# All phases at once by a table of steps, chunks of 2, 4, 4, 4, 2 tiles, and an fp32 down product with G stationary

## The edit

The lags are replaced by a table AT, which gives for every operation the step of each tile, pair, chunk or unit. Each engine issues its operations in the order of these steps. The chunks of the experts become 2, 4, 4, 4 and 2 tiles, the layout groups of QM pairs of tiles, and the routing has a round for each chunk. Each use of PSUM is put on one bank, and waits for the use before it on that bank. x and the context come in already turned (copies of the inputs in transposed layout); the norm's mean is taken out through a centred Wq, and its scale is applied in the rotation. The down product is plain fp32, with a tile of G as the stationary operand and the weights moving, so that its output needs no turn; its bias is a row of the product with the router's weights. The split of G into high and low parts is gone, and GpSimd weights the units. The residual of attention is added by VectorE. Both maxima of a tile are one reduction.

```diff
+CHUNKS = (2, 4, 4, 4, 2)
...
-LAG = {
...
+AT = {
+    "project": (60, 67, 92, 114, 166, 176, 199, 246, 303, 383, 426, 515, 574, 629, 770, 837),
...
+    "up1": (544, 697, 708, 721, 732, 746, 872, 888, 910, 935, 958, 975, 1015, 1040, 1057, 1082, 1195, 1231, 1247,
+        1264, 1289, 1333, 1358, 1377, 1395, 1416, 1508, 1541, 1570, 1609, 1633, 1652, 1676, 1715, 1738, 1756, 1772,
+        1791, 1807, 1830, 1857, 1867, 1879, 1890, 1903),
...
+        LOOK = {what: {} for what in AT}
+        for what, steps in AT.items():
+            for i, s in enumerate(steps):
+                LOOK[what].setdefault(s, []).append(i)
+        def at(s, what):
+            return LOOK[what].get(s, [])
+        USES = (("maxima0", "m", lambda i: 2), ("maxima1", "m", lambda i: 3), ("turn_m", "t", lambda i: 3),
+                ("scores0", "s0", lambda i: 2), ("scores1", "s1", lambda i: 3), ("project", "a", project_bank),
+                ("logits", "l", lambda i: 0), ("turn_stacks", "k", stack_bank), ("turn_x2", "x", lambda i: 1),
+                ("turn_c", "c", lambda i: 1), ("values", "v", out_bank), ("turn_y", "y", out_bank),
+                ("project_out", "o", out_bank), ("up1", "h1", lambda u: 5), ("up3", "h3", lambda u: 6))
+        turns = {b: [] for b in range(8)}
...
+            for what, kind, of in USES:
+                for i in at(s, what):
+                    turns[of(i)].append((kind, i))
+            for u in at(s, "down"):
+                if unit(u)[1] == JE:
+                    turns[7].append(("Y", unit(u)[0]))
+        BEFORE = {}
+        for b in range(8):
+            for k in range(1, len(turns[b])):
+                BEFORE[(b, turns[b][k])] = turns[b][k - 1]
...
-            def lo_g(u):
-                pool.wait_ge(gh_ready, u + 1)
-                if u >= 2:
-                    pool.wait_ge(Y_part, u - 1)
-                g_.tensor_tensor(Gl[:, u % 2], G32[:, u % 2], Gh[:, u % 3].bitcast(F32), ALU.subtract) \
-                  .then_inc(gl_ready, 1)
+            def weigh(u):
+                n, j = unit(u)
+                v = expert(u)
+                pool.wait_ge(U_ready, u + 1)
+                pool.wait_ge(spread_done[v % WR], 16 * (P // I) * (v // WR + 1))
+                if u >= GR:
+                    pool.wait_ge(Y_part, u - GR + 1)
+                w = width(n)
+                g_.tensor_tensor(Gs[:, u % GR, 0:w], W[:, v % WR, 0:w], U[:, u % UR, 0:w], ALU.mult) \
+                  .then_inc(G_ready, 1)
...
-                dst = G32 if j == JE else U
-                v_.scalar_tensor_tensor(out=dst[:, u % 2], in0=bank(pair_of(u)[0] + 1),
-                                        scalar=pb[:, B_B3 + j:B_B3 + j + 1], in1=sil[:, u % 2],
-                                        op0=ALU.add, op1=ALU.mult).then_inc(U_ready, 1)
-                if j < JE:
-                    dve.wait_ge(U_ready, u + 1)
-                    v = n * JE + j
-                    dve.wait_ge(spread_done[v % WR], 16 * (P // I) * (v // WR + 1))
-                    v_.tensor_tensor(G32[:, u % 2], W[:, v % WR], U[:, u % 2], ALU.mult).then_inc(G_ready, 1)
+                if j == JE and u >= GR:
+                    dve.wait_ge(Y_part, u - GR + 1)
+                if j < JE and u >= UR and unit(u - UR)[1] < JE:
+                    dve.wait_ge(G_ready, expert(u - UR) + 1)
+                dst = Gs[:, u % GR, 0:w] if j == JE else U[:, u % UR, 0:w]
+                v_.scalar_tensor_tensor(out=dst, in0=bank(6)[:, 0:w], scalar=pb[:, B_B3 + j:B_B3 + j + 1],
+                                        in1=sil[:, u % 2, 0:w], op0=ALU.add, op1=ALU.mult).then_inc(U_ready, 1)
...
+            def stats2_(i):
+                dve.wait_ge(wo_done, i + 1)
+                v_.tensor_tensor(xs[:, i], bank(out_bank(i))[:, TURN:TURN + P], xs[:, i], ALU.add) \
+                  .then_inc(x1_ready, 1)
                 dve.wait_ge(x1_ready, i + 1)
...
+            def find_max(i):
...
+                dst = mx[:, p % 2].rearrange("p (r s m) -> p m s r", r=2, s=NS)[:, tl * BT:tl * BT + BT]
+                v_.tensor_reduce(dst, ps[:, 2:2 + BT].rearrange("p b (s r k) -> p b s r k", s=NS, r=2), X, ALU.max) \
+                  .then_inc(mx_ready, 1)
...
+            def bank_free(b, kind, i):
+                if (b, (kind, i)) in BEFORE:
+                    for s, count in read(*BEFORE[(b, (kind, i))]):
+                        pe.wait_ge(s, count)
+            pe.wait_ge(loaded_a, 16)
+            t_.matmul(bank(0)[:, 0:C], ctr, wq, start=True, stop=True).then_inc(wq_done, 1)
...
-                t_.transpose(bank(i % 2)[:, 0:P], xh[:, i % 2], ident)
-                t_.transpose(bank(i % 2)[:, P:2 * P], cs[:, i % (CR * TG)], ident).then_inc(T_done, 1)
...
+                t_.matmul(bank(b)[:, C:3 * C], cT[:, n % CR, c], wkv, start=True, stop=True)
+                t_.matmul(bank(b)[:, 0:C], xT[:, n % CR, c], wqc[:], start=True, stop=True).then_inc(qkv_done, 1)
...
+            def up1(u):
+                n, j = unit(u)
+                bank_free(5, "h1", u)
+                if j == JE:
+                    pe.wait_ge(x2l_ready, FIRST[n] + CHUNKS[n])
+                if u == 0:
+                    pe.wait_ge(wl_ready, 2)
+                split(bank(5)[:, 0:width(n)], 0, j, n).then_inc(H1_done, 1)
+            def up3(u):
+                n, j = unit(u)
+                bank_free(6, "h3", u)
+                split(bank(6)[:, 0:width(n)], 1, j, n).then_inc(H3_done, 1)
+            def down(u):
+                n, j = unit(u)
+                if j == JE:
+                    bank_free(7, "Y", n)
+                    pe.wait_ge(U_ready, u + 1)
+                    if n == 0:
+                        pe.wait_ge(loaded_w[2], 16)
+                        pe.wait_ge(loaded_k, 16)
                 else:
...
-            def down(u):
-                n, j = unit(u)
-                pe.wait_ge(gl_ready, u + 1)
...
+                    pe.wait_ge(G_ready, expert(u) + 1)
                 if j == 0:
                     pe.wait_ge(cT_ready, n + 1)
-                split(bank(6 + n % 2), 2, j, Gh[:, u % 3], Gl[:, u % 2],
-                      start=j == JE, stop=j == JE - 1) \
-                    .then_inc(Y_part, 1)
-                if j == 0:
-                    if n == 0:
-                        pe.wait_ge(loaded_k, 16)
-                    t_.matmul(bank(6 + n % 2), b2[:], c32[:, n % 2], start=False, stop=False)
...
+                for t in range(CHUNKS[n]):
+                    c = slice(P * t, P * t + P)
+                    last = t_.matmul(bank(7)[:, c], Gs[:, u % GR, c], wd[:, P * j:P * j + P],
+                                     start=j == JE and t == 0,
+                                     stop=j == JE - 1 and t == CHUNKS[n] - 1)
+                    if j == 0:
+                        last = t_.matmul(bank(7)[:, c], c32[:, n % 2, c], b2[:], start=False, stop=False)
+                last.then_inc(Y_part, 1)
```

More of the change, by code:

```diff
@@ L47 @@
 MROW = 3 * D
-TG = 4
-G = T // TG
+QG = 2
+NQ = T // QG
 NP = H // 2
@@ L101, in program @@
-def program(nc, x, ctx_in, pack_a, pack_b, pack_k, w1, w3, w2, out):
+CHUNKS = (2, 4, 4, 4, 2)
+NC = len(CHUNKS)
+FIRST = [sum(CHUNKS[:n]) for n in range(NC)]
+CHUNK_OF = [n for n in range(NC) for _ in range(CHUNKS[n])]
+LAST = [FIRST[n] + CHUNKS[n] - 1 for n in range(NC)]
+RT = max(CHUNKS)
+QR = 4
+SR = 4
+VR = 8
+CR = 2
+RB = 3
+RE = 3
+P3 = 3
+PHR = 3
+PLR = 2
+X2R = 2
+WR = 3
+GR = 3
+UR = 2
+K1 = 33
+ROUTE_STEPS = 28
+A_CTR, A_WQ, A_WK, A_WV = 0, 128, 256, 384
+A_N = 512
+R_COS, R_SIN, R_ID = 0, 256, 512
@@ L102, in program, with project_bank, stack_bank, out_bank @@
+STEPS = 1 + max(max(v) for v in AT.values())
+def project_bank(i):
+    return 7 if i < 8 and i % 2 else 0
+def stack_bank(i):
+    return 6 if i < 4 and i % 2 else 1
+def out_bank(i):
+    return 5 if i < 0 and i % 2 else 4
+def program(nc, x, xt_in, ct_in, pack_a, pack_r, pack_b, pack_k, w1, w3, w2, out):
     with ExitStack() as st:
@@ L134, in program @@
         x2f = sb("x2f", [P, RB, P])
[L136 to L143, removed]
+        P32 = sb("P32", [P, P3, 1024])
+        Ph = sb("Ph", [P, PHR, 1024], F16)
+        Pl = sb("Pl", [P, PLR, 1024], F16)
+        stk = sb("stk", [P, SR, 2, NS, QG * P], F16)
+        QM = sb("QM", [P, QR, NS * QG * BT, HQ, S], F16)
+        rt = sb("rt", [P, 2, 2, 2 * C])
+        rs = sb("rs", [P, RE, 2 * C])
+        ex = sb("ex", [P, RE, 2 * NS * P], F16)
+        c32 = sb("c32", [K1, 2, CH])
         lgs = sb("lgs", [P, T, E])
@@ L149, in program @@
         cc = sb("cc", [P, T, E])
[L152 to L163, removed]
         sil = sb("sil", [P, 2, CH])
[L165 to L168, removed]
         W = sb("W", [P, WR, CH])
-        yo = sb("yo", [P, 2, CH])
-        ob = sb("ob", [P, 2, CH])
+        late = sb("late", [P, (GR + UR) * CH])
+        wraw = [late[:, n * J * P:(n + 1) * J * P] for n in range(2)]
+        Gs = late[:, 0:GR * CH].rearrange("p (s m) -> p s m", s=GR)
```

(214 more changed lines are left out.)

861 lines of the change are left out of this document (335 added, 526 removed), and 3 rows, old and new, of the table AT.

## What the kernel has to compute

```python
x = x + xattn(layernorm(x), ctx, ctx, Wq, Wk, Wv, Wo)   # 16 heads of 8, rotary q and k
x = x + ffn(layernorm(x))
# ffn:
scores = softmax(xf @ gate_w.T); biased = scores + gate_b
keep   = best 2 of 4 groups by the sum of each group's top 2
idx    = top 2 of the kept experts; weights = scores at idx
h1 = einsum('td,edi->tei', xf, We1) + be1                # 16 experts of 64, all computed
h3 = einsum('td,edi->tei', xf, We3) + be3
yo = einsum('tei,eid->ted', silu(h1) * h3, We2) + be2
y  = sum over e of combine[t, e] * yo[t, e]              # combine is 0 off the chosen two
z  = silu(xf @ ws1 + bs1) * (xf @ ws3 + bs3) @ ws2 + bs2 # the shared expert
return y + z
```

## Where the time went without the edit

| | before |
|---|---|
| median of 3 runs | 234.56 us (232.77 to 234.63) |
| the profiled execution: time, span | 233.9 us, 232.1 us |
| TensorE busy | 181.4 us (78%) |
| VectorE busy | 173.2 us (75%) |
| ScalarE busy | 158.8 us (68%) |
| GpSimd busy | 149.4 us (64%) |
| chain that ended last, by engine | TensorE 32%, VectorE 27%, GpSimd 18%, issue 8%, DMA 6%, ScalarE 4% |
| mean granted TensorE clock | 0.898 |

### Profiler output for the unedited kernel

How to read it: one execution, slowest core, us unless ns; L and a number is a source line. 1 busy time by engine, 2 the same in 40 slices (tenths; PEclk the granted TensorE clock), 3 DMA queues, 4 the chain that set the end, 5 groups by cost and what they waited for, 6 DMA issues and landing times.

```text
span 232.1 us, 4679 instructions
## 1 busy us (share of the span) xinstructions
PE 181.4 (78%) x1504; PEld 138.4 (60%) x1504; DVE 173.2 (75%) x453; ACT 158.8 (68%) x318; POOL 149.4 (64%) x183
## 2 busy tenths in 40 slices
PE   0667655967696997868777979974799999999952
PEld 0545534846465766646676756853567868885831
DVE  4699999997697895446987795999868567746831
ACT  8897999795697799998525934672456665646531
POOL 1747579978099799999964365452475656647570
PEclk9997999797999799796555779999999999999997
DMA  6940150505015000000000233304041272145401
GB/s 209 346 177 1 47 82 12 88 10 89 4 20 77 4 4 3 3 3 0 1 6 0 88 99 93 90 7 137 22 138 69 64 214 90 54 140 156 150 8 45
DMA packets 29768, 16.54 MB, mean 71 GB/s; under 512 B 18784, under 2 KB 25072, under 8 KB 29744
## 3 DMA queue, kind: packets, MB, share of 16 engines
q1 hardware_dynamic: 29744, 16.25, 25.7%
HBM read 12.90 MB, written 1.18 MB: 61 GB/s over the span
## 4 chain that ended last, share of the span: by engine, by line
PE 32%; DVE 27%; POOL 18%; issue 8%; DMA 6%; ACT 4%; SPq 2%; POOLq 1%; DVEq 0%; ACTq 0%
PE ps L1158 7%; POOL shared L514 6%; PE ps L1159 6%; PE ps L1160 6%; DVE G L956 3%; DVE mx L826 3%; POOL Gl L539 3%; POOL rs L470 3%; PE ps L1082 2%; DVE U L949 2%; PE ps L1204 2%; PE ps L1056 2%; DVE yt L844 2%; POOL rstd L521 1%; DMA QM<-stq 1%
## 5 line engine op out<-in xcount | busy, mean ns | idle before, releaser
L539 POOL TENSOR_TENSOR Gl<-G,Gh 128x512 fp32r<-128x512 f32 x36 | 51.9, 1447 | 41.7 <-ACT Gh L697 37.3
L514 POOL TENSOR_TENSOR shared<-shared 128x1024 f16<-128x1024 f32 x16 | 34.0, 2129 | 8.2 <-ACT shared L642 8.1
L697 ACT CAST Gh<-G 128x512 fp32r<-128x512 f32 x36 | 22.2, 618 | 23.5 <-DVE G L956 19.5
L949 DVE SCALAR_TENSOR_TENSOR U<-ps,pb,sil 128x512 f32<-128x512 f32 x32 | 23.8, 745 | 17.1 <-POOL Gl L539 13.3
L685 ACT ACTIVATE sil<-ps,pb 128x512 f32<-128x512 f32 x36 | 24.7, 687 | 17.3 <-PE ps L1160 15.0
L956 DVE TENSOR_TENSOR G<-W,U 128x512 f32<-128x512 f32 x32 | 30.2, 945 | 4.1 <-DMA W<-c_rows 2.9
L826 DVE TENSOR_REDUCE mx<-ps 128x8 f32<-128x512 f32 x32 | 20.9, 689 | 6.0 <-PE ps L1056 5.7
L634 ACT ACTIVATE shared<-ps 128x512 f32<-128x512 f32 x32 | 17.7, 593 | 4.6 <-PE ps L1082 3.2
L1158 PE MATMUL ps<-x2h,w3h 128*128 128x512 f32 x36 | 14.7, 407 | 5.5 <-DVE U L949 3.9
L470 POOL TENSOR_TENSOR rs<-rt 128x256 f32<-128x256 f32 x16 | 11.6, 727 | 10.4 <-DVE rt L791 10.2
L1158 PE MATMUL ps<-Gh,w2h 128*128 128x512 f32 x36 | 15.0, 417 | 2.8 <-POOL Gl L539 2.8
(11 more groups left out here) (130 smaller groups left out, 559.8 us busy)
## 6 DMA issues: line engine op xcount, KB each, us to landing
W<-c_rows SPq DMA_DIRECT2D x64, 128.0 KB, 2.9
QM<-stq SPq DMA_DIRECT2D x16, 128.0 KB, 3.7
shared<-in_w SPq DMA_DIRECT2D x3, 576.0 KB, 6.5
xs<-in_x SPq DMA_DIRECT2D x4, 256.0 KB, 5.9
cs<-in_ctx SPq DMA_DIRECT2D x4, 256.0 KB, 4.2
out<-ob SPq DMA_DIRECT2D x4, 256.0 KB, 3.0
pa<-in_a SPq DMA_DIRECT2D x1, 512.0 KB, 4.8
QM<-mneg SPq DMA_DIRECT2D x16, 4.0 KB, 1.8
```

The source lines that it names most:

```text
L514: g_.tensor_tensor(Pl[:, i % 2], P32[:, i % 2], Ph[:, i % RP], ALU.subtract).then_inc(pl_ready, 1)
L539: g_.tensor_tensor(Gl[:, u % 2], G32[:, u % 2], Gh[:, u % 3].bitcast(F32), ALU.subtract) \
L697: a_.copy(Gh[:, u % 3], G32[:, u % 2]).then_inc(gh_ready, 1)
L949: v_.scalar_tensor_tensor(out=dst[:, u % 2], in0=bank(pair_of(u)[0] + 1), scalar=pb[:, B_B3 + j:B_B3 + j + 1], in1=sil[:, u % 2], op0=ALU. ...
```

## A guess before measuring

The prediction took TensorE's own sum to set the end: 185 us, plus about 8 us until the first data is rotated, 4 us for the last store and 11 us of waits between, gives 208 us, range 195 to 226 us.

## Measured

The edit cost 5.3% of the run time.

| | before | after |
|---|---|---|
| median | 234.38 us (232.77 to 234.63, 4 runs) | 246.52 us (244.64 to 248.3, 4 runs) |
| ratio | 1 | 1.0532, 95% interval 1.0429 to 1.0635 |
| span of the profiled execution | 232.1 us | 246.4 us |
| TensorE busy, and idle (span less busy) | 181.4, 50.7 us | 194.7, 51.7 us |
| VectorE, ScalarE, GpSimd busy | 173.2, 158.8, 149.4 us | 172.4, 131.5, 137.8 us |

The change makes the kernel 5.3% slower. ScalarE and GpSimd lost 27 and 12 us of work, VectorE kept its sum, TensorE's grew by 13 us, and TensorE's idle time is what it was. Each kernel runs in a faster or a slower state; the ratios and their intervals take only the executions in the faster one, the medians take all.

The account below looks back on a forecast made before the run.

Parts of the forecast that it names:

- Little of that idle time should remain: Whole kernel: starting a small first chunk's expert work early removes most of TensorE's about 51 us idle time.
- the 8 us for the start: Start of the kernel: TensorE waits about 8 us until the first data is rotated.
- VectorE was taken as a sum, and as a light one: VectorE over the kernel: loses 30.2 us, gains perhaps 16 us from routing rounds, residual adds and rotations, so about 160 us.
- TensorE's sum: TensorE over the kernel: +32 us for the down product and bias, 21 us gone elsewhere; 192 us by rows, taken as 185.
- the granted clock would rise: TensorE: 185 us taken instead of 192 us, since part of the rows ran below the full clock (mean 0.898).
- The other side: Whole kernel: in-order queues keep stalling, 192 us of TensorE plus 51 us idle gives 243 us; slower by over 1% 0.10.
- Unloading engines: GpSimd gives up 51.9 us and takes about 46 us of weighting, VectorE falls to about 160 us; TensorE sets the end.
- the forecast: Whole kernel 208 us, with TensorE at 185 us and its waits about 8, 4 and 11 us.

## Looking back

### Why the prediction was wrong

**The main cause: VectorE waits for GpSimd in the routing.** The kernel after takes 246.5 us. With the two-input operations of its routing replaced by one-input ones of the same size, order and waits (the choice of experts is then left out), it takes 227.8 us, 3.1% faster than the kernel before. So 18.7 us, more than all of the 12.1 us by which it is slower, hang on small operations that stand still: one that takes 0.23 us alone took 1.81 us beside GpSimd's 2.14 us subtraction, and ended 0.1 us after it. Of the routing's 150 instructions, 24 took over 0.1 us longer than the shortest of their line and shape, and all 24 ended within 0.1 us after the end of a GpSimd instruction; 21.7 of the routing's 53.8 us were above its shortest forms, against 4.6 of 27.6 us in the three rounds before, where 10 instructions were lengthened in this way. With GpSimd's two long instructions cut into pieces of 256 columns and nothing else changed, no routing operation takes over 0.78 us, and the kernel takes 239.5 us. The granted clock is not the cause: at a mean clock of 0.885 the kernel after took 247.6 us, at 0.886 the one with one-input routing took 227.2 us and the kernel before 233.6 us.

The Trainium skill has this rule, in "SBUF — State Buffer", section "Who interferes with whom": a VectorE instruction with two SBUF inputs, or in a 2-port mode, and a GpSimd instruction that reads SBUF lock one pair of ports for a whole instruction, whichever began first, while `tensor_reduce` does not contend on trn2. By that section the trace agrees: reductions took 0.20 to 0.21 us in the mean through all of it, the division of y, with one of its inputs in PSUM, 0.22 us in the mean of 64, and the waits end with GpSimd's instruction.

**"Little of that idle time should remain" was the step that failed.** The prediction counted TensorE's idle time as 8 us at the start, 4 at the end and 11 between, 23 us in all. It stayed at 51.7 us, as large as before. Of it 15.2 us hang on the waits of the routing: without them 36.5 us are left. Of these 36.5 us, 21.4 us lie in the first 60 us, where TensorE works 38.6 us; in the kernel before it works 36.9 us there, so 23.1 us are idle. So the early attention phase is hardly denser than before. The first product for the maxima starts at 21.4 us, when the first layout transfer has landed; the 8 us for the start were taken from the first data alone.

**VectorE was taken as a sum, and as a light one.** It was put at 160 us and measured 172.4 us. The routing alone grew by 25.3 us (53.8 less 28.5, with the copies of the logits in both), where 16 us had been allowed for all additions together. But the sum did not set the time: without any routing the kernel takes 225.9 us, hardly less than the 227.8 us with 30.2 us of unblocked routing. What counted was a blocked operation at the head of an in-order queue, which holds up what stands behind it, and TensorE with it: TensorE's waits for the division of y fell from 10.4 to 0.2 us with the one-input routing.

**TensorE's sum came out near by luck: its terms were rows, and rows overlap.** The prediction added and subtracted rows, got 192 us and took 185 us; it was 194.7 us. All rows of TensorE in the kernel before come to 291 us, within 181.4 us of busy time. What the change took away (the three passes of the down product, the old bias product, the turns and the identity product) is 69.3 us by its rows, but filled 53.7 us with overlaps counted once, and in only 34.6 us of these did nothing else run on TensorE. What came, the fp32 down product and its bias, was priced at 80 us, from a product of that shape at 0.5 us; its rows are 45.3 + 7.8 = 53.1 us, 27 us less, and it was alone on TensorE for 40.5 us. So the price and the savings were both too large. The rest of TensorE's work grew from 146.8 to 154.2 us. With the fp32 down product alone in the kernel before, the rows would give 1.6 us less (41.3 + 7.8 for 43.8 + 4.5 + 2.4); the sum grew by 5.8 us. Nor do the products alone fix the sum: with GpSimd's instructions in pieces and the same products it was 199.1 us, at a mean clock of 0.907.

The prediction also assumed that the granted clock would rise; its mean fell from 0.898 to 0.849. From 60 to 90 us, where TensorE worked 21.8 of 30 us, it was granted 0.61 in the mean, most of that stretch at the lower level of 1.2 GHz; with the waits of the routing gone it worked 23.8 us there at 0.85, the mean of the run was 0.916 and the sum 190.1 us. Whether the waits lowered the clock is not shown: with GpSimd's instructions in pieces it was 0.61 there as well, and in the first 60 us, ahead of the routing, the executions with and without the waits also differed (0.77 against 0.88). Not all growth is the clock: the k and v product took 15.7 us against 11.8 us in the kernel before, and still 16.0 us at the mean of 0.916.

**The other side was seen, with half of its reason.** 192 us of TensorE and the 51 us of idle time as before, 243 us, is close to the 246.5 us measured. The reason given was in-order queues that stall, with one bank for each half of the up product. A queue did stall, VectorE's, but the banks did little: TensorE's recorded waits ahead of those passes are small, 2.8 us for VectorE's product and 1.4 us for silu, against 10.4 us for the turn of y behind VectorE's division.

The waits of the kernel after, by engine and line (us in total, times, longest us):

```profile
PE ps L1087 <- DVE yt L856: 10.4, 5, 3.8
PE ps L1042 <- DMA QM<-stk: 4.4, 3, 1.8
...
PE ps L1130 <- DVE late L963: 2.8, 3, 2.4
...
PE ps L1130 <- ACT sil L732: 1.4, 3, 1.1
```

With the one-input routing the first of these rows shrinks to 0.2 us, and the layout transfers lead:

```profile
PE ps L1040 <- DMA QM<-stk: 6.0, 4, 1.8
PE ps L1060 <- DMA QM<-mneg: 4.9, 3, 2.6
PE ps L1002 <- DMA pa<-in_a: 3.5, 1, 3.5
```

**Unloading engines was no gain.** The prediction held that GpSimd's and VectorE's lighter sums left TensorE to set the end. With the fp32 down product alone in the kernel before, GpSimd and ScalarE lose 53 and 23 us, and the kernel takes 236.2 us against 233.6 us: where it acts, TensorE works 89.0 of 94.4 us, and its own sum grew by 5.8 us.

What stays open: why the kernel would still take 227.8 us without these waits, 20 us above the forecast. In that profiled execution TensorE works 190.1 us, 5 us above the forecast, and idles 36.5 us, 13.5 us above it, most of it in the first 60 us; no kernel was run to test what holds that stretch.

### What to carry to other kernels

Before overlapping phases, look which operations of VectorE read two SBUF tensors and what GpSimd runs beside them: a chain of small ones is cheap while GpSimd rests, and each link can cost up to a whole GpSimd instruction when it works. In a profile, compare the mean of a group with its shortest instruction; a mean of three times the shortest on a tiny shape points to a wait that no row of idle time shows; then look whether the long ones end with an instruction of GpSimd. Where the overlap is wanted, keep GpSimd's instructions short or such a chain on operations with one input from SBUF, and price TensorE's products by the time from the start of one to the start of the next, since their rows overlap and do not add up.

### What the runs showed of the hardware

- A blocked operation is counted as busy: VectorE's sum of 172.4 us holds 21.7 us of routing time above its shortest forms, and the page shows no idle time for it (0.3 us or less ahead of these groups).
- Also an operation on 8 elements a partition with one input in SBUF (a tensor_scalar, L927) waits: 2.05 us at 74.50 us, beside a GpSimd subtraction that began at 74.40 us and ran 2.1 us; alone it took 0.17 us.
- Rows of TensorE's products overlap: at the full granted clock passes of 512 columns start 0.23 to 0.24 us apart and are recorded as 0.39 to 0.40 us, passes of 256 columns start 0.12 us apart and are recorded as 0.28 us.
- An fp32 product of 128 columns whose stationary block changes each time took 0.315 us (45.3 us for 144), not the 0.5 us of the row it was priced from.
